# Attention and mixed-expert kernel on eight cores: low parts of the probabilities ahead of the sums in four batches, and the last expert's gate moved to its hidden values

### What is the reference?

```python
def xattn(q, kv, w_q, b_q, w_kv, b_kv, w_out, b_out):      # 16 heads of 16
    qp = heads(q @ w_q + b_q)
    kp, vp = split_heads(kv @ w_kv + b_kv)
    attn = softmax(einsum('bhqd,bhkd->bhqk', qp, kp) * 0.25)
    out = einsum('bhqk,bhkd->bhqd', attn, vp)
    return merge_heads(out) @ w_out + b_out

def ffn(x, gW1, gb1, gW2, gb2, eW1, eb1, eW2, eb2):        # x turned to (position, batch, 256)
    h = relu(einsum('bsh,oh->bso', x, gW1) + gb1)
    g = (einsum('bsh,eh->bse', h, gW2) + gb2).mean(axis=1) # 8 gates for each position
    W1, b1 = einsum('be,eoi->boi', g, eW1), g @ eb1        # 1024 x 256
    W2, b2 = einsum('be,eoi->boi', g, eW2), g @ eb2        # 256 x 1024
    y = relu(einsum('bsi,boi->bso', x, W1) + b1)
    return einsum('bsi,boi->bso', y, W2) + b2

x = x + xattn(layernorm(x), ctx, ...)                      # x (16,112,256), ctx (16,375,256)
x = x + ffn(layernorm(x), ...)
```

### Which lines change?

On DVE, in steps 2 to 5, the low part of the probabilities of batch s-1 now comes straight behind the high part of the context; the two sums of batch s-2 that stood ahead of it are made one step later, one behind each of the two row maxima. The reduction that makes `at_position` moves from step 2 to the start of the program. In the experts, the hidden values are multiplied once more by the last expert's gate into the high and low tiles `ht_last`, in the place of gated tokens that are no longer read; the last expert's products read these, and its outputs are added to y without a multiplication.

```diff
--- before.py
+++ after.py
@@ -198,6 +198,7 @@
         at_gated = late.at
         gated_parts = late.take("gated_parts", [P, E - 1, 2, TT, IT, TR], F32R)
 
+        ht_last = Region(at_gated, late.at).take("ht_last", [P, HT, 2, TOK], F32R)
         recip_rep = Region(at_gated, late.at).take("recip_rep", [P, 2, TOK], F32)
 
 
@@ -273,6 +274,7 @@
         z_mm, z_scaled = sem("z_mm"), sem("z_scaled")
         mid_mm, y_begun = sem("mid_mm"), sem("y_begun")
         h_mm, h_done, ht_high, ht_low = sem("h_mm"), sem("h_done"), sem("ht_high"), sem("ht_low")
+        last_scaled, last_high, last_low = sem("last_scaled"), sem("last_high"), sem("last_low")
         y_mm, y_mult, y_done, out_stored = sem("y_mm"), sem("y_mult"), sem("y_done"), sem("out_stored")
 
         def three(pe, out_ap, left, right, tiles, first=True, last=True):
@@ -687,6 +689,11 @@
                 act.activation(ht_parts[:, 2 * i:2 * i + 2, 0, :],
                                banks[:, A_BANKS[i], 0:2 * TOK].rearrange("p (j t) -> p j t", j=2), ACT.Relu).then_inc(ht_high, 1)
 
+            def last_hidden_high(i):
+                act.wait_ge(last_scaled, i + 1)
+                act.activation(ht_last[:, 2 * i:2 * i + 2, 0, :],
+                               banks[:, A_BANKS[i], 0:2 * TOK].rearrange("p (j t) -> p j t", j=2), ACT.Copy).then_inc(last_high, 1)
+
             for k in range(IT):
                 tokens_gated_high(1, k)
             tokens_gated_high(2)
@@ -698,6 +705,8 @@
                 if 4 <= n - 2 < E:
                     tokens_gated_high(n - 2)
                 chunk_high(n)
+                if S * E + 8 <= n < S * E + 8 + PC:
+                    last_hidden_high(n - S * E - 8)
 
                 for s in range(S):
                     if n == FIRST + (E - 1) * (s + 1) - 1 + WPARTS:
@@ -800,6 +809,9 @@
 
             dve.wait_ge(masks_set, 1)
             dve.tensor_reduce(pair_rows[:], block_rows[:].rearrange("p (r m) -> p m r", m=2), AX_X, ALU.add).then_inc(pairs_set, 1)
+            dve.wait_ge(ident_set, 1)
+            dve.tensor_reduce(at_position[:], ident[0:ROWS, 0:ROWS].rearrange("p (j t) -> p t j", j=HH), AX_X, ALU.add)\
+                .then_inc(position_set, 1)
             dve.wait_ge(x_loaded[0], 16)
             statistics(x_sb, 0)
             aggregate(mean_var, 1, tiles=(0,))
@@ -842,18 +854,17 @@
             for s in range(2, B + 1):
                 if s < B:
                     row_max(s, 0)
+                if s - 1 in LATE_BATCHES:
+                    sums_out(s - 3, 0)
                 if s < B:
                     row_max(s, 1)
+                if s - 1 in LATE_BATCHES:
+                    sums_out(s - 3, 1)
                 if s in LATE_BATCHES:
                     unit_low(late_unit(s, 0))
                     unit_low(late_unit(s, 1))
                 if s + 2 < B:
                     context_high(s + 2)
-                if s == 2:
-
-                    dve.tensor_reduce(at_position[:], ident[0:ROWS, 0:ROWS].rearrange("p (j t) -> p t j", j=HH), AX_X, ALU.add)\
-                        .then_inc(position_set, 1)
-
                 if s == 8:
                     dve.wait_ge(wo_loaded, 16)
                     dve.tensor_reduce(wo_sum[:], wo_sb[:, :, 0:C], AX_X, ALU.add).then_inc(wo_step, 1)
@@ -868,9 +879,6 @@
 
                     dve.wait_ge(exp_done, 2 * B)
                     dve.reciprocal(recip[:], sums[:]).then_inc(recip_done, 1)
-                if s in LATE_BATCHES:
-                    for k in range(IT):
-                        sums_out(s - 2, k)
                 if 0 <= s - 1 < B:
                     probs_low(s - 1)
                 if s == B:
@@ -975,6 +983,20 @@
                                          in0=banks[:, A_BANKS[i], 0:2 * TOK].rearrange("p (j t) -> p j t", j=2), scalar=0.0,
                                          in1=ht_parts[:, 2 * i:2 * i + 2, 0, :], op0=ALU.max, op1=ALU.subtract)\
                     .then_inc(ht_low, 1)
+
+            def last_hidden_scaled(i):
+
+                pre = banks[:, A_BANKS[i], 0:2 * TOK].rearrange("p (q t) -> p q t", t=NT)
+                dve.wait_ge(h_mm, ST)
+                dve.wait_ge(ht_low, i + 1)
+                dve.scalar_tensor_tensor(out=pre, in0=pre, scalar=0.0,
+                                         in1=gate_rep[:, E - 1].unsqueeze(1).to_broadcast([P, 2 * B, NT]), op0=ALU.max, op1=ALU.mult)\
+                    .then_inc(last_scaled, 1)
+
+            def last_hidden_low(i):
+                dve.wait_ge(last_high, i + 1)
+                dve.tensor_tensor(ht_last[:, 2 * i:2 * i + 2, 1, :], banks[:, A_BANKS[i], 0:2 * TOK].rearrange("p (j t) -> p j t", j=2),
+                                  ht_last[:, 2 * i:2 * i + 2, 0, :], ALU.subtract).then_inc(last_low, 1)
 
             def chunk_lows(start, end):
                 for n in range(start, end):
@@ -1029,6 +1051,10 @@
                 dve.wait_ge(y_mm, e + 1 if wait is None else wait)
                 count = tiles.stop - tiles.start
                 scaled = banks[:, y_bank(e, tiles.start), tiles.start * TOK:tiles.stop * TOK].rearrange("p (k t) -> p k t", k=count)
+                if e == E - 1:
+                    need(dve, y_done, e)
+                    dve.tensor_tensor(y_t[:, tiles], scaled, y_t[:, tiles], ALU.add).then_inc(y_done, 1)
+                    return
                 dve.tensor_tensor(scaled.rearrange("p k (b t) -> p (k b) t", b=B), scaled.rearrange("p k (b t) -> p (k b) t", b=B),
                                   gate_rep[:, e].unsqueeze(1).to_broadcast([P, count * B, NT]), ALU.mult).then_inc(y_mult, 1)
                 y_steps[0] += 1
@@ -1045,6 +1071,12 @@
                     chunk_lows(NCHUNK - 1, NCHUNK)
                 if pair < PAIRS - 1:
                     add_expert(2 * pair + 1)
+                if pair == 0:
+                    for i in range(PC):
+                        last_hidden_scaled(i)
+                if pair == 1:
+                    for i in range(PC):
+                        last_hidden_low(i)
             for k in range(IT):
                 add_expert(E - 1, slice(k, k + 1), E + k)
 
@@ -1336,6 +1368,8 @@
                 if i == 0:
                     pe.wait_ge(*chunk_low(n))
                     pe.wait_ge(ht_low, c + 1)
+                if e == E - 1:
+                    pe.wait_ge(last_low, c + 1 if k == 1 else PC)
                 if c == 0 and k == 0:
                     if pair == 0:
                         pe.wait_ge(y_begun, 1)
@@ -1345,7 +1379,7 @@
                 at = j * C + k * P
                 for m in range(2):
                     last = tile_three(pe, banks[:, y_bank(e, k), k * TOK:k * TOK + TOK], lambda a: w_parts[:, slot(n), a, m, at:at + P],
-                                      lambda b: ht_parts[:, 2 * c + m, b], first=c == 0 and m == 0 and (k == 0 or e == E - 1),
+                                      lambda b: (ht_last if e == E - 1 else ht_parts)[:, 2 * c + m, b], first=c == 0 and m == 0 and (k == 0 or e == E - 1),
                                       last=c == PC - 1 and m == 1)
                 if c == PC - 1 and (k == 1 or e == E - 1):
                     last.then_inc(y_mm, 1)
```

### What did one profiled run look like?

The page is one execution under the profiler, slowest core; times in us unless marked ns, Lnnn a source line. Parts: engine busy times, 40 slices in busy tenths (PEclk is TensorE's granted clock), DMA queues, the critical chain, the costliest instruction groups (busy, mean ns, idle before and its releaser), DMA issues.

```text
span 196.5 us, 3830 instructions; the slowest of 8 cores (194.1 to 196.5 us)
## 1 busy us (share of the span) xinstructions
PE 188.3 (96%) x1502; PEld 177.4 (90%) x1502; DVE 124.8 (64%) x232; ACT 97.7 (50%) x181; POOL 118.4 (60%) x76
## 2 busy tenths in 40 slices
PE   6989989999999979999999999999999999999993
PEld 6977778889998879999769999999999999999993
DVE  1776898884996897777645699719013463453623
ACT  2157857764635746768661255744445533344200
POOL 4068396785996997865863189976584443333400
PEclk9999999999999999999999999999999999999999
DMA  5925567868589889940262300773977675662001
GB/s 114 276 84 158 158 152 185 223 137 256 140 207 285 248 191 291 284 176 2 63 173 90 107 0 11 213 210 98 327 214 218 191 216 170 188 208 103 3 0 47
DMA packets 13362, 31.52 MB, mean 160 GB/s; under 512 B 1632, under 2 KB 6688, under 8 KB 13344
## 3 DMA queue, kind: packets, MB, share of 16 engines
q1 hardware_dynamic: 13072, 31.15, 54.9%
q10 hardware_dynamic: 272, 0.13, 0.3%
HBM read 31.04 MB, written 0.23 MB: 159 GB/s over the span
## 4 chain that ended last, share of the span: by engine, by line
PE 70%; DVE 9%; DMA 8%; POOL 6%; ACT 3%; issue 2%; POOLq 0%
PE banks L307 41%; DMA ct_raw<-in_ctx_t 8%; PE banks L1065 7%; PE banks L1131 4%; POOL ct_parts L496 3%; PE banks L292 3%; PE banks L1280 3%; PE banks L1106 2%; DVE ct_parts L777 2%; DVE qt_parts L799 2%; POOL cn_parts L501 2%; DVE ut L794 2%; PE banks L295 2%; PE banks L1160 1%; PE banks L1235 1%
## 5 line engine op out<-in xcount | busy, mean ns | idle before, releaser
L540 POOL TENSOR_TENSOR w_parts<-raw,w_parts 128x1024 fp32r<-128x1024 f32 x20 | 48.7, 2446 | 31.8 <-ACT w_parts L583 27.1
L583 ACT ACTIVATE w_parts<-raw 128x1024 fp32r<-128x1024 f32 x30 | 31.8, 1059 | 31.7 <-PE banks L307 29.0
L307 PE MATMUL banks<-ht_parts,w_parts 128*128 128x224 f32 x384 | 43.0, 274 | 0.0
L307 PEld LDWEIGHTS banks<-ht_parts,w_parts 128*128 128x128 f32 x384 | 43.0, 192 | 0.0
L496 POOL TENSOR_TENSOR ct_parts<-ct_raw,ct_parts 128x752 fp32r<-128x752 f32 x15 | 27.2, 1816 | 21.6 <-DVE ct_parts L777 13.7
L307 PE MATMUL banks<-gated_parts,w_parts 128*128 128x224 f32 x336 | 38.2, 275 | 0.0
L307 PEld LDWEIGHTS banks<-gated_parts,w_parts 128*128 128x128 f32 x336 | 37.8, 192 | 0.1
L1065 PE MATMUL banks<-ct_parts,qt_parts 128*112 128x376 f32 x180 | 34.1, 336 | 0.6 <-DVE qt_parts L799 0.6
L1065 PEld LDWEIGHTS banks<-ct_parts,qt_parts 128*112 128x112 f32 x180 | 30.3, 175 | 1.4 <-DVE qt_parts L799 0.8
L292 PE MATMUL banks<-pt_parts,cn_parts 128*128 128x448 f32 (+1 forms) x90 | 30.8, 389 | 0.0
L501 POOL TENSOR_TENSOR cn_parts<-cn_raw,cn_parts 128x768 fp32r<-128x768 f32 x15 | 28.0, 1865 | 4.2 <-ACT cn_parts L552 4.2
(11 more groups left out here) (123 smaller groups left out, 204.2 us busy)
## 6 DMA issues: line engine op xcount, KB each, us to landing
raw<-in_w SPq DMA_DIRECT2D x30, 512.0 KB, 4.5
cn_raw<-in_ctx_n SPq DMA_DIRECT2D x15, 384.0 KB, 5.4
ct_raw<-in_ctx_t SPq DMA_DIRECT2D x15, 375.0 KB, 6.1
z_raw<-in_w SPq DMA_DIRECT2D x2, 512.0 KB, 8.2
cn_last_raw<-in_ctx_n SPq DMA_DIRECT2D x1, 384.0 KB, 5.5
ct_third_raw<-in_ctx_t SPq DMA_DIRECT2D x1, 375.0 KB, 7.9
wq_raw<-in_wq SPq DMA_DIRECT2D x1, 256.0 KB, 4.4
wk_raw<-in_wkt SPq DMA_DIRECT2D x1, 256.0 KB, 4.7
```

What stands on the lines that cost most here:

```text
L307: mm = pe.matmul(out_ap, left(a), right(b), start=first and n == 0, stop=last and n == len(PASSES) - 1, skip_group_check=True)
L540: pool.tensor_tensor(w_parts[:, slot(n), 1], raw[:, slot(n)], w_parts[:, slot(n), 0], ALU.subtract)\
L583: act.activation(w_parts[:, slot(n), 0], raw[:, slot(n)], ACT.Copy).then_inc(w_high, 1)
```

### How long did it take before?

| | |
|---|---|
| Median of 3 runs | 196.52 us (196.11 to 196.76) |
| Profiled execution, its own time | 198.2 us |
| Its span, slowest core (core 1) | 196.5 us (cores 194.1 to 196.5) |
| PE busy | 188.3 us, 96% |
| PE weight load busy | 177.4 us, 90% |
| DVE busy | 124.8 us, 64% |
| POOL busy | 118.4 us, 60% |
| ACT busy | 97.7 us, 50% |
| Chain that ended last | PE 70%, DVE 9%, DMA 8%, POOL 6%, ACT 3%, issue 2% |
| Granted TensorE clock, mean by core | 0.997 to 1.000 |

### Did it help?

The kernel needs nearly the same time, 0.37% less.

The changed kernel took 196.12 us (median of 22 runs, 195.72 to 196.81) against 196.70 us for the kernel before in the same comparison (median of 22, 196.11 to 197.98). The ratio is 0.9963 with a 95% interval of 0.995 to 0.9977, a gain of 0.73 us (0.45 to 0.98). The means of the runs are also 0.73 us apart (196.85 and 196.12 us), the medians 0.58 us. The shortest run is 0.39 us shorter, the longest 1.17 us: the spread of the runs has shrunk as well.

What follows compares the result with a forecast made beforehand. The prediction took TensorE, busy for 96% of the span, to bound the kernel. From 196.52 us it took 0.43 us at the end and 0.35 us in the attention, giving 195.7 us, with a range of 195.1 to 196.4 us.

Steps and rivals of the forecast that it cites:

- 0.43 us at the end: Behind the last product one multiplication of 0.40 us falls away, with its issue some 0.43 us.
- 0.35 us in the attention: Half of TensorE's 0.68 us shorter wait in step 2 counted as gain, with an even chance of all or little.
- the four extra multiplications and four extra subtractions: In the second layer, on VectorE and ScalarE, idle while TensorE works without a gap; expected to cost nothing.
- The forecast's first step: In step 2, VectorE's sums (1.16 us) delay the low part; moving it ahead cuts TensorE's wait from 0.93 to 0.25 us.
- The step that failed: In the attention steps after step 2, TensorE has no such wait, so nothing is gained there directly.
- the late sums would only hold up the second row maximum: On VectorE the moved sums delay that maximum by about 0.6 us, which the earlier low part should cover.
- the half of the 0.68 us that would survive the context loads: Earlier VectorE frees raw buffers and starts context loads earlier; queueing for memory loses the gain; 0.35 us counted.
- The rival of the forecast: Sums between maxima delay query units and context parts about 0.6 us, loads issue later: about 197.2 us; slower by over 0.3%: 0.07.

### Why the prediction came out near, and which step of it failed

The forecast was 195.7 us from 196.52 us, a gain of 0.8 us made of 0.43 us at the end and 0.35 us in the attention, with a range of 195.1 to 196.4 us. Measured were 196.12 us and a ratio of 0.9963 to the kernel before in the same comparison, which is 0.73 us less. The forecast's sum was near. Its account of the end was right and its account of the attention was wrong; that the 0.35 us for the attention came near what was left of it is luck.

The main cause of the gain is the multiplication that no longer stands behind the last product: 0.42 of the 0.73 us, and on every core. The experts, from their first gated weights to the end, took 83.78 to 83.84 us on the eight cores against 84.21 to 84.27 us, and with the last gate moved alone they took the same 83.8 us. The forecast had 0.43 us. The time of the slowest core did not show it by itself: with the last gate alone the ratio was 0.9988 (0.9957 to 1.0019). The rest of the gain, some 0.3 us here, comes from the attention and depends on how late the context loads are; on another chip the attention order alone gained 0.7 us. That the four extra multiplications and four extra subtractions cost nothing also held: VectorE's busy time rose from 124.8 to 128.0 us, and the experts took no longer for it. Both the multiplications and the subtractions lie on VectorE; ScalarE makes four copies, the high parts, which the forecast did not count.

The forecast's first step, that VectorE's sums in its step 2 make TensorE wait, was read rightly. TensorE's wait for the low part of the probabilities, 0.93 us, fell to 0.25 us, by the 0.68 us that had been forecast. The stretch in which this wait lies, from the scores of batch 3 to those of batch 4, became only 0.57 us shorter, 5.50 us for 6.07 us, since the next gap there grew by 0.15 us, from 0.33 to 0.48 us. The change also moved a small reduction (`at_position`) from VectorE's step 2 to the start, which the forecast did not name; moved alone it brought the stretch to 5.80 us. What moving the sums alone would bring was not tried.

The step that failed is "In the following steps there is no such wait, so I expect nothing from them directly", with the sentence that the late sums would only hold up the second row maximum. The late sums hold TensorE. They read the two accumulator banks that the next weighing of the context writes, and made one batch later they stand in the same step as that weighing. The next three steps (from the scores of batches 4, 5 and 6) grew from 5.35, 5.39 and 4.43 us to 5.50, 5.50 and 4.82 us, 0.65 us in all, and used up the 0.57 us. With only the first batch's sums late they went back to 5.35, 5.39 and 4.43 us while the first step kept its 5.50 us, and scores 3 to scores 15 took 57.21 us (median of the cores) against 57.70 us on the least disturbed core before. The least span of a core fell by 0.60 us, from 193.70 to 193.10 us. The wait for these banks could be read in the kernel's code, where each weighing needs the count of sums of the batch before; a forecast has to ask of each moved reader who writes its source next.

In the Trainium skill, the page "PSUM — Partial Sum Buffer", section "PSUM bank collisions raise a hardware error", says to guard this memory with semaphores by bank and quadrant rather than by address. This kernel holds each weighing until the sum that reads its bank is counted as done, and the trace agrees: the weighing's weights come 0.11 us behind that sum's end in the steps of batches 4 and 6.

The forecast gave the attention 0.35 us as the half of the 0.68 us that would survive the context loads. The gain came by another way. On cores where no load is late the changed order gives nothing: with only a third of each context loaded, the order before and the changed one took 196.48 and 196.49 us. Late loads cost little on that chip, for the kernel before with full loads took 196.63 us there. With full loads on another chip, the changed order alone had a ratio of 0.9965 (0.9942 to 0.9987); there the least span of a core stayed (193.65 against 193.70 us) and the longest fell from 195.70 to 194.95 us. Steps longer than 4.62 us, where about 4.55 us is undisturbed, were 24 of 128 in the two profiles with full loads and the order before (steps 7 to 14, eight cores each, with and without the last gate's change), 9 of 128 in the two with the changed order, and none of 64 in either order with short loads. That late loads stretch these steps is shown by the short loads; that the changed order makes fewer loads late is what the profiles and the spans say together, on few executions.

By which way it does so is open. One candidate: counted from the scores of batch 3, the raw context of batch 8 was asked for at 13.37 us before and at 12.97 us after, and TensorE comes to the step that waits for it at 21.31 us in place of 21.23 us, so the load has 0.48 us more. Against its being the whole of it, with only the first batch's sums late both moments came about 0.6 us earlier and the load had no more time, yet only 4 of 64 steps were stretched and the longest span fell by 0.70 us as well. Another candidate, not tried apart: the load of the output weights (`wo_sb`, 256 KB) that stands ahead of it in the queue is asked for earlier by more, at 9.62 us in place of 10.30 us.

In the comparison of the whole change, the measured 0.73 us less the end's 0.42 us, and with the steps' 0.08 us lost added back, leaves some 0.4 us for the loads; that is worked out, and the interval of the 0.73 us (0.45 to 0.98) makes it 0.1 to 0.6 us.

The rival of the forecast, a slower kernel at about 197.2 us by later loads, did not come: the load that was followed, that of batch 8, is asked for 0.40 us earlier.

### What carries over to other kernels?

Before a reader of an accumulator bank is moved later, look up the next writer of that bank: here freeing VectorE early in one step only moved TensorE's wait behind the same sums, 0.57 us gained and 0.65 us lost. If only one step shows the wait, try the change in that one alone; the other steps had 1.03 us of idle VectorE time ahead of the low part in which the sums had cost nothing. Here that kept the 0.57 us in the steps and on the least disturbed core, but the time of the slowest core was not shown to be better for it: ratios of 0.997 (0.9945 to 0.9996) with one batch's sums late and 0.9965 (0.9942 to 0.9987) with those of all four. Read such a change on the least disturbed core and on the most disturbed one apart, because a change in the order can leave the first as it was and still move the slowest core, which sets the time.

### What was not expected of the hardware?

The time from the request of batch 8's raw context (375 KB) to the start of VectorE's high part of it was 6.7 to 8.9 us on the eight cores of the kernel before, and up to 9.5 us with the last gate moved alone. In these two kernels the step from the scores of batch 7 was stretched where that high part started later than about 22.0 us behind the scores of batch 3 (22.12 us gave 4.65 us, 22.88 us gave 5.42 us); at 21.88 us it was not (4.53 us). The same kernel before took 197.38 us on one chip and 196.63 us on another, with the least span of a core nearly the same (193.70 and 193.60 us).

In the Trainium skill, the page "DMA: Bandwidth & Descriptors", section "Latency and other measured facts", gives 0.2 us on average and 2 us at high load for an access to the memory; no run here shows a single access.
